# Edge scatters on four semaphores in turn, each issued once the fourth last has landed

### What is the reference?

```python
xn = _layernorm(x)
x = x + _L0_gnn_ref(xn, src, dst, deg, ...) + _L0_mix_ref(xn[None], ...)[0]   # mix: attention block
x = x + _L0_ffn_ref(_layernorm(x)[None], ...)[0]
xn = _layernorm(x)
x = x + _L1_gnn_ref(xn, edge_index, edge_weight, ...) + _L1_mix_ref(xn[None], ...)[0]
x = x + _L1_ffn_ref(_layernorm(x)[None], ...)[0]                              # top 2 of 8 experts
# the two sums over edges:
neigh_sum = jax.ops.segment_sum(x[edge_src], edge_dst, num_segments=n)                      # L0_gnn
...
agg = jax.ops.segment_sum(h[src_f] * norm[:, None], dst_f, num_segments=n) + b_conv         # L1_gnn
```

### What does the change do?

The one semaphore becomes four. Scatter number e counts on semaphore e % 4, and from the fifth on GpSimd waits, before it issues scatter e, until scatter e - 4 and all before it on that semaphore have landed. The wait at the end becomes four waits, one for each semaphore. FULL is 312, so that the last scatter is number 312.

```diff
             for e in range(n * SECTION + first * BANK, min(n * SECTION + last * BANK, FULL + 1)):
                 rows = P if e < FULL else REST
+                if e >= 4:
+                    pool.wait_ge(g.scattered[e % 4], 16 * (e // 4))
                 nc.gpsimd.indirect_dma_start(
                     g.sorted_edges, bass.IndirectOffsetOnAxis(ap=self.edge_slot[0:rows, e:e + 1], axis=0),
-                    self.records[0:rows, e, :], None).then_inc(g.scattered, 16)
-        pool.wait_ge(g.scattered, 16 * (FULL + 1))
+                    self.records[0:rows, e, :], None).then_inc(g.scattered[e % 4], 16)
+        g.wait_scattered(pool)
...
-        self.scattered, self.rows_scattered = m.sem("scattered"), m.sem("rows_scattered")
+        self.scattered, self.rows_scattered = [m.sem(f"scattered{i}") for i in range(4)], m.sem("rows_scattered")
...
+    def wait_scattered(self, engine):
+        for i in range(4):
+            engine.wait_ge(self.scattered[i], 16 * (FULL // 4 + (FULL % 4 >= i)))
```

### What did one profiled run look like?

The page is one execution under the profiler, slowest core; times in us unless marked ns, Lnnn a source line. Parts: engine busy times, 40 slices in busy tenths (PEclk is TensorE's granted clock), DMA queues, the critical chain, the costliest instruction groups (busy, mean ns, idle before and its releaser), DMA issues. The chain is left out here.

```text
span 1821.4 us, 25832 instructions
## 1 busy us (share of the span) xinstructions
PE 1653.8 (91%) x7876; PEld 1086.4 (60%) x7877; DVE 872.6 (48%) x2140; ACT 572.5 (31%) x1576; POOL 717.5 (39%) x803
## 2 busy tenths in 40 slices
PE   6299798995888888996999997999999999999998
PEld 5144335453777776453444556677676776767765
DVE  8944666465999999886566573000000000000002
ACT  0111101343999997012111161122121221212213
POOL 3777777777999997701111005000000000052005
PEclk9599898998999999997999997999999999999999
DMA  9000571011300001104000409545032400520004
GB/s 260 2 2 2 186 237 30 19 25 27 63 1 0 0 0 43 16 11 151 0 1 0 176 33 314 220 189 214 17 146 104 176 17 17 206 75 17 17 17 124
DMA packets 76132, 143.93 MB, mean 79 GB/s; under 512 B 21797, under 2 KB 23333, under 8 KB 71849
## 3 DMA queue, kind: packets, MB, share of 16 engines
q1 hardware_dynamic: 49415, 118.44, 18.9%
q0 software_dynamic: 18976, 10.95, 2.6%
q10 hardware_dynamic: 7682, 13.87, 2.3%
HBM read 107.61 MB, written 35.56 MB: 79 GB/s over the span
## 5 line engine op out<-in xcount | busy, mean ns | idle before, releaser
L384 POOL DMA_INDIRECT sorted_edges<-fa_records,fa_edge_slot x313 | 317.0, 1013 | 123.5 <-issue 100.5
L2181 PEld LDWEIGHTS et_ps_h<-ex_turned,arena 128*128 128x128 f32 x3072 | 348.5, 193 | 17.1 <-issue 17.1
L2181 PE MATMUL et_ps_h<-ex_turned,arena 128*128 128x128 f32 x3072 | 348.8, 276 | 5.9 <-issue 5.9
L2191 PE MATMUL et_ps_y<-arena,et_hidden_t 128*128 x768 | 337.5, 592 | 0.0
L2091 DVE TENSOR_SCALAR ex_turned<-et_ps_t,ex_ln_g,ex_ln_b 128x128 f32<-128x128 f32 x96 | 32.8, 403 | 583.9 <-PE et_ps_t L2161 583.9
L1165 POOL TENSOR_SCALAR ad_row<-iota,ad_edges 128x128 fp32r<-128x128 f32 x360 | 235.6, 670 | 26.1 <-PE ad_ps L1235 23.8
L2191 PEld LDWEIGHTS et_ps_y<-arena,et_hidden_t 128*128 128x128 f32 x768 | 142.2, 190 | 160.7 <-issue 160.7
L2062 POOL DMA_INDIRECT xn_rows<-slot_out,from_slots x10 | 12.1, 1215 | 475.0 <-POOLq L2059 472.2
L1214 ACT ACTIVATE ad_row_high<-ad_row,ad_edges 128x128 fp32r<-128x128 f32 x432 | 168.4, 390 | 18.1 <-POOL ad_row L1165 16.8
L1234 PE MATMUL ad_ps<-ad_to,ad_row_high 128*128 128x320 f32 x432 | 144.5, 345 | 32.3 <-ACT ad_row_low L1215 32.3
L1215 ACT ACTIVATE ad_row_low<-ad_row,ad_edges 128x128 fp32r<-128x128 f32 x432 | 167.3, 387 | 0.0
(11 more groups left out here) (421 smaller groups left out, 2046.7 us busy)
## 6 DMA issues: line engine op xcount, KB each, us to landing
arena<-L_ffn_W SPq DMA_DIRECT2D x16, 4096.0 KB, 18.8
slot_rows<-fa_zeros SPq DMA_DIRECT2D x1, 7424.0 KB, 27.9
slot_out<-fa_zeros SPq DMA_DIRECT2D x1, 7168.0 KB, 50.8
slot_out<-et_y ACTq DMA_DIRECT2D x24, 256.0 KB, 2.0
et_rows_in<-slot_rows ACTq DMA_DIRECT2D x24, 256.0 KB, 2.7
sorted_edges<-fa_records,fa_edge_slot POOLq DMA_INDIRECT x313, 2.1
arena<-x SPq DMA_DIRECT2D x1, 2240.0 KB
neighbour<-fa_Wv SPq DMA_DIRECT2D x10, 224.0 KB
```

The lines of the kernel that those rows point to most:

```text
L384: nc.gpsimd.indirect_dma_start(g.sorted_edges, bass.IndirectOffsetOnAxis(ap=self.edge_slot[0:rows, e:e + 1], axis=0), self.records[0:rows, ...
L2181: last = pe.matmul(ps_h[:, f % 2, i, :], x.weights[:, at:at + P], turned[:, k, :], start=(k == 0), stop=(k == KD - 1))
L2191: last = pe.matmul(ps_y[:], hidden_t[:, i, :], x.weights[:, bass.ds(buffer * (2 * HALF) + (HALF + i * D), D)], start=(i == 0), stop=(i == ...
```

### How fast was the old version?

| what | value |
|---|---|
| time, median of 3 runs | 1826.2 us (1822.96 to 1826.95) |
| the profiled execution's own time | 1823.16 us |
| its span in the trace | 1821.4 us |
| PE busy | 1653.8 us, 91% of the span |
| VectorE (DVE) busy | 872.6 us, 48% |
| ScalarE (ACT) busy | 572.5 us, 31% |
| GpSimd (POOL) busy | 717.5 us, 39% |
| the scatters (L384), 313 of them | 317.0 us busy, 1013 ns mean, 123.5 us idle before them |

### Faster or slower?

The kernel now needs 0.57% more time.

| | before | changed |
|---|---|---|
| median of 8 runs | 1823.82 us (1821.44 to 1826.95) | 1834.49 us (1833.15 to 1835.93) |
| ratio | | 1.0057, 95% interval 1.0046 to 1.0068 |
| the profiled execution's own time, its span | 1823.16, 1821.4 us | 1834.29, 1832.5 us |

The change costs 10.7 us. The median before is that of all its runs beside the changed kernel; the three first ones gave 1826.2 us.

What follows compares the result with a forecast made beforehand. GpSimd's chain of 313 edge scatters was taken to gate the adjacency stage; 10 to 13 us of waits at 200 to 260 us and 3 us in early rounds made plus 14 us, from about 1826 to 1840 us, range 1833 to 1850.

Steps and rivals of the forecast that it cites:

- a delay of the scatters passes to the end one to one: Edge scatters up to about 447 us: the edge sort gates the adjacency stage, so whatever the scatter chain gains or loses is passed on.
- a met wait is free, from one unit boundary: Thirteenth scatter, behind the wait for the second unit's slots: it starts after the same 0.30 us as its neighbours.
- 10 to 13 us beside the zero fill and 3 us in the first scatters: Scatters at 200 to 260 us: 9.5 rounds at 1.0 to 1.4 us; first twelve: two rounds at 1.4 us.
- about two late rounds at the start and 38 scatters in the fill: Rounds of four scatters limited by one landing: two early, and 9.5 from about 38 of the 44 at 200 to 260 us.
- adds 309 waits and removes nothing: GpSimd's chain of 313 edge scatters: the change only adds waits, 309 of them, and takes nothing away.
- forecast plus 14 us: Whole kernel: the sum of 10 to 13 us at 200 to 260 us and 3 us in two early rounds.
- The forecast level of 1840 us: Whole kernel: predicted time with the change, range 1833 to 1850 us, against about 1826 us without slowdown.
- The strongest way to no slowdown: Scatters' mean 1013 against median 967 ns is GpSimd's full queue; bound removes 14 us, about 1826 us; within 0.2%: chance 0.12.

### Why the prediction came out as it did

The change made the kernel 10.7 us slower, 1834.49 against 1823.82 us. The main cause is that GpSimd now waits, before it issues an edge scatter, for the fourth last one, and while other transfers keep the DMA busy a scatter takes longer to land (a median of 6.4 us beside the zero fill) than four issues take (5.1 us). 27 waits end with such a landing and add 13.3 us between the scatters. With the 309 waits alone taken out the kernel took 1819.22 us, so they cost 13.5 to 15 us. With the zero fill (14.6 MB) moved out of the scatters' way the changed kernel took 1824.86 us, its late waits added only 4.4 us, and the kernel before with the fill moved in the same way took 1822.90 us. Splitting one semaphore into four, without the waits, took 4.4 us off the kernel before.

- The prediction said that a delay of the scatters passes to the end one to one. In the trace it did: the last scatter started 9.0 us later, the adjacency block 8.9 us later, and VectorE's attention work ended at the same time. The span grew by 11.1 us.
- It said that a met wait is free, from one unit boundary. With 305 waits for the eighth last scatter on eight semaphores the kernel took 1817.87 us, not apart from the 1819.22 us of four semaphores without waits, and only one gap of 0.3 us was put down to a landing.
- It expected 10 to 13 us beside the zero fill and 3 us in the first scatters, from landings of 5.8 to 6.5 us against 5.1 us for four issues. The trace has 17.5 - 22 x 0.30 = 10.9 us and 3.9 - 5 x 0.30 = 2.4 us. Both terms hold, the second on the small side. It expected about two late rounds at the start and 38 scatters in the fill; a round of four rarely showed as one long wait, but as up to four shorter ones.
- The step that missed is "adds 309 waits and removes nothing". With the split two pauses of GpSimd of 2.97 us are gone, ahead of scatters 113 and 226, which stood in the trace of before as a longest "issue" gap of 3.0 us in a chain of 0.30 us gaps. They are 5.3 us in the trace, and the kernel with four semaphores and no waits took 4.4 us less than the kernel before. That more than covers the distance from the forecast plus 14 us to the measured plus 10.7 us. That the 4.4 us are the pauses' is likely by their size but not shown: the trace of that kernel has no pauses, and yet a span of 1821.3 us against 1821.4 us before.
- The forecast level of 1840 us also started from a median of 1826.2 us of three runs; eight gave 1823.82 us, 2.4 us less. The two misses add up: the measured 1834.49 us lies 5.5 us under the forecast, near the lower end of its range.
- The strongest way to no slowdown, that GpSimd is held up by its own full queue in the slower scatters and that the bound takes this away, did not come: the scatters' mean went from 1013 to 1016 ns, where 46 ns less were at stake.
- A term that the prediction had not: 2.2 of the 11.1 us of the span arise far behind the change, where GpSimd scatters rows for the experts and pauses 8.38 us in place of 5.82 us ahead of the eighth. That isn't the waits' doing, as the kernel with four semaphores and no waits has 8.28 us there. It seems to go with the split: the two kernels on one semaphore have 5.8 and 5.9 us, the four on four semaphores 8.2 to 8.4 us, those on two and eight 7.1 and 6.4 us. What sets this length wasn't settled.

The Trainium skill bears on two of these points. The page "DMA: Bandwidth & Descriptors", section "Queues, rings and completion order", says that each DMA engine goes round robin between the queues for which it has work, a packet at a time. The traces agree in so far as a small scatter landed after 6.4 us beside the fill and after 2.1 us with the fill moved away; no run here shows the turns themselves. The same page, section "Why a DMA increments its semaphore by 16 and not by 1", advises a semaphore for each slot in flight rather than for each stream, for a wait on one transfer while a later one is in flight. Here nobody reads a single scatter's result, so the waits protect nothing that the final wait didn't; no run here shows a fault that they would mend.

### What carries over to other kernels?

A bound on transfers in flight is free as long as (depth x issue period) is longer than the longest landing, not the median one: here 4 x 1.27 = 5.1 us against landings of 2.1 us in most stretches and 6.4 us in the busy ones cost 13.3 us of waiting, and 8 x 1.27 = 10.2 us against a longest landing of 8.3 us was free. A wait for the second last (2 x 1.27 = 2.54 us) was late 23 times even outside the busy stretches, and that kernel took 1878.12 us. Look up landings stretch by stretch, and find what else moves there. When an edit has two parts, cost each: here the split of the semaphore saved 4.4 us, and the waits on it cost three times that.

### What did the hardware show that was not expected?

- A pause of GpSimd between two indirect DMAs, of 2.97 us in place of 0.30 us, with nothing in the profile that ends it. With one semaphore it came ahead of scatters 113 and 226, in both traces that had one. With two semaphores the pauses were 3.08 us ahead of 113 and 1.69 us ahead of 225. With four semaphores or eight there was none in four traces, but 1.65 and 1.66 us ahead of 113 and 223 in the fifth, where GpSimd waited for the second last scatter. Four semaphores without waits took 4.4 us less than one (1819.2 against 1823.6 us); two took 1821.4 us, and eight, with a wait for the eighth last, 1817.9 us, and neither the step from one to two nor that from four to eight is clear of noise.
- In each of the eight traces one scatter between 430 and 434 us lasts 2.0 to 3.0 us in place of 0.97 us, beside a VectorE memset of 1536 columns that takes 1.34 us. Where the scatter starts 0.25 to 0.27 us ahead of the memset it lasts 2.97 to 2.99 us (six traces), where it starts 0.69 us behind the memset's start it lasts 2.02 or 2.03 us (two traces). In all eight it ends 1.37 to 1.39 us after the memset's end, though it is not always the same scatter (number 304 in three traces, others from 262 to 306 in five). So the delay goes with what VectorE does there and not with the count. That it is the memset, and not the adds that follow it at a fixed distance, is not shown, as no run here took either away. In the kernel before:

```profile
433.84 2.97 POOL L384 DMA_INDIRECT sorted_edges<-fa_records,fa_edge_slot  x1 [0.30 <-issue]
434.09 1.34 DVE L817 MEMSET arena<- 128x1536 f32 x1 [0.45 <-DVE arena L807]
```
